# Paged attention inside a two-layer kernel: keys gathered transposed by page, values by indirect gathers, one subtraction moved

### Which function is being tuned?

```python
def _L1_cond_ref(x, Wq, Wk, Wv, Wo, q_norm_w, k_norm_w, k_cache, v_cache, block_table, cache_seqlens):
    q = jnp.einsum('bsd,ed->bse', x, Wq).reshape(bsz, seqlen, HQ, D)
    k = jnp.einsum('bsd,ed->bse', x, Wk).reshape(bsz, seqlen, HK, D)
    v = jnp.einsum('bsd,ed->bse', x, Wv).reshape(bsz, seqlen, HK, D)
    q = _rope(_rmsnorm(q, q_norm_w), pos)
    k = _rope(_rmsnorm(k, k_norm_w), pos)
    kc = k_cache[block_table].reshape(bsz, L, HK, D)     # block_table: [8, 16] page numbers, 0..63
    vc = v_cache[block_table].reshape(bsz, L, HK, D)
    k_all = jnp.concatenate([kc, k], axis=1)
    v_all = jnp.concatenate([vc, v], axis=1)
    scores = jnp.einsum('bqhd,bkhd->bhqk', q, k_all_rep) * SCALE     # heads repeated 4 times
    scores = jnp.where(valid, scores, -1e+30)
    probs = jax.nn.softmax(scores, axis=-1)
    o = jnp.einsum('bhqk,bkhd->bqhd', probs, v_all_rep)
    return jnp.einsum('bse,de->bsd', o, Wo)
```

### What does the change do?

The cached keys are stored in memory transposed inside each page, and 16 DMAs of 128 rows by 128 bytes bring them into one [128, 512] buffer, with the head dimension on the partitions. The transposition on TensorE and the wait for it go; ScalarE and VectorE read the high and low part from that buffer instead of from the PSUM bank. SP waits for the low part of the keys of step v ahead of the page loads of step v+2, instead of for the transposition and for the low part of the values. The values are rows of a table in memory, and POOL issues four indirect DMAs of 128 rows by 512 bytes in each step, between the reciprocal root and the normalisations, with a small copy of the row numbers ahead of them. The row numbers of all steps are computed once in the first layer by VectorE, and POOL issues the gathers of the first two steps at the end of the first layer. The subtraction that makes the low part of the next weights moves from POOL to VectorE, behind the first low part of the probabilities.

```diff
--- before.py
+++ after.py
...
@@ -165,11 +165,19 @@
 
     def load():
         for j, page in enumerate(pages, first):
-            sp.dma_start(kv[PSIZE * (j % PPT):PSIZE * (j % PPT + 1), j // PPT, :],
-                         t["kv"][bass.ds(hk, 1), bass.ds(page, 1)].rearrange("a b t n -> (a b t) n")
-                         ).then_inc(s_kv, 16)
+            sp.dma_start(kraw[:, PSIZE * j:PSIZE * (j + 1)],
+                         t["k_pages"][bass.ds(hk, 1), bass.ds(page, 1)].rearrange("a b d n -> (a b d) n")
+                         ).then_inc(s_k, 16)
 
     return load
+
+
+def gather_values(nc, t, rows, vraw, s_v):
+
+
+    for c in range(CT):
+        nc.gpsimd.indirect_dma_start(vraw[:, c, :], None, t["v_rows"],
+                                     bass.IndirectOffsetOnAxis(rows[:, c:c + 1], 0)).then_inc(s_v, 16)
 
 
 def first_layer(nc, sem_ctx, s_spare, t, shared, scratch):
...
@@ -330,7 +342,7 @@
                 if st.has(0, B):
 
                     u, quarter = divmod(st.value, B // 2) if st.fixed else (1, p)
-                    load_pages(nc, sp, t, shared, u, 0, shared.kv[u], shared.s_kv[u], NPP // 4 * quarter, NPP // 4)()
+                    load_pages(nc, sp, t, shared, u, 0, shared.kraw[u], shared.s_k[u], NPP // 4 * quarter, NPP // 4)()
                 if st.fixed and st.value == B - 1:
                     sp.wait_ge(s_tab[0], 32)
                     sp.wait_ge(s_st[0], 32)
...
@@ -517,6 +529,12 @@
                     nc.gpsimd.memset(shared.attn[:, x1_at:x1_at + 2 * DM], 0.0)
 
             run_steps(pool, 0, 4, B, END, body)
+            pool.wait_ge(s_rows_out, 1)
+            for u in two:
+                nc.gpsimd.tensor_copy(shared.rows[u][:, :], shared.row_table[:, u * CT:(u + 1) * CT]).then_inc(s_rows_out, 1)
+            pool.wait_ge(s_rows_out, 3)
+            for u in two:
+                gather_values(nc, t, shared.rows[u], shared.vraw[u], shared.s_v[u])
 
         @block.vector
         def _(dve):
...
@@ -576,6 +594,18 @@
                 last.then_inc(s_factor, 1)
 
             angles()
+            dve.wait_ge(s_pages, 16)
+            chain(nc.vector.tensor_copy(row_f[:, :], page_i[:, :]))
+            chain(nc.vector.tensor_scalar(quarter[:, :], tok[:, :], float(PSIZE), None, ALU.is_ge))
+            for g in range(2, PPT):
+                chain(nc.vector.scalar_tensor_tensor(out=quarter[:, :], in0=tok[:, :], scalar=float(g * PSIZE), in1=quarter[:, :],
+                                                     op0=ALU.is_ge, op1=ALU.add))
+            chain(nc.vector.tensor_scalar(row_f[:, :], row_f[:, :], quarter[:, :], float(PSIZE), ALU.subtract, ALU.mult))
+            chain(nc.vector.tensor_scalar(row_f[:, :], row_f[:, :], tok[:, :], None, ALU.add))
+            for hk in range(HK):
+                last = nc.vector.tensor_scalar(shared.row_table[:, hk * B * CT:(hk + 1) * B * CT], row_f[:, :],
+                                               float(hk * PAGES * PSIZE), None, ALU.add)
+            last.then_inc(s_rows_out, 1)
             for c in range(2, CH):
                 dve.wait_ge(s_w0_hi, c + 1)
                 at = slice(c * L0COLS, (c + 1) * L0COLS)
...
@@ -727,9 +758,8 @@
                 if st.has(0, STEPS) and st.has(2, STEPS):
                     b = st.number(lambda v: (v + 2) & (B - 1))
                     hk = st.number(lambda v: (v + 2) >> 3 & (HK - 1))
-                    load = load_pages(nc, sp, t, shared, b, hk, kv[p], s_kv[p])
-                    sp.wait_ge(ev["kc_put"], st.past())
-                    sp.wait_ge(ev["v_out"], st.past())
+                    load = load_pages(nc, sp, t, shared, b, hk, kraw[p], s_k[p])
+                    sp.wait_ge(ev["kc_lo"], st.past())
                     st.hold()
                     load()
 
...
@@ -780,8 +810,8 @@
 
                     if kt >= 2:
                         pe.wait_ge(ev[f"pt_lo_out{kt - 2}"], st.past(-1))
-                    elif st.has(0, STEPS):
-                        pe.wait_ge(ev["kn_lo" if kt else "kc_lo"], st.past())
+                    elif kt and st.has(0, STEPS):
+                        pe.wait_ge(ev["kn_lo"], st.past())
                     else:
                         pe.wait_ge(ev[f"pt_lo_out{4 - kt}"], st.past(-2))
                     bank = ring[kt % 2]
...
@@ -855,12 +885,6 @@
                     last.then_inc(ev["q_put"], 1)
                 if st.has(-1, STEPS):
                     values_product(KT - 2)
-                if st.has(1, STEPS):
-                    pe.wait_ge(s_kv[st.parity(1)], st.loads(1, NPP))
-                    pe.wait_ge(ev["pt_lo_out4"], st.past(-1))
-                    for c in range(CT):
-                        last = nc.tensor.transpose(ring[0][:, c * 128:(c + 1) * 128], kv[i1][:, c, 0:D], ident[:, :])
-                    last.then_inc(ev["kc_put"], 1)
                 if st.has(-1, STEPS):
                     values_product(KT - 1)
 
...
@@ -885,8 +909,9 @@
                     act.wait_ge(ev["wo_done"], st.past(-3))
                     nc.scalar.copy(o_hi[:, :], o_bank[:, :]).then_inc(ev["o_hi_out"], 1)
                 if st.has(0, STEPS):
-                    act.wait_ge(ev["kc_put"], st.past())
-                    nc.scalar.copy(kt_hi[:, 0:L], ring[0][:, :]).then_inc(ev["kc_hi"], 1)
+                    act.wait_ge(s_k[st.parity()], st.loads(0, NPP))
+                    act.wait_ge(ev["s_put3"], st.past(-1))
+                    nc.scalar.copy(kt_hi[:, 0:L], kraw[i0][:, :]).then_inc(ev["kc_hi"], 1)
                 if st.has(0, CHUNKS - AHEAD):
 
                     act.wait_ge(s_raw[st.parity()], st.loads())
...
@@ -970,13 +995,14 @@
                     nc.gpsimd.tensor_scalar(rms[i1][:, :], ssum[:, :], 1.0 / D, NORM_EPS, ALU.mult, ALU.add).then_inc(ev["ms"], 1)
                     pool.wait_ge(ev["ms"], st.past(1))
                     nc.gpsimd.tensor_tensor(rms[i1][:, :], rms[i1][:, :], half_neg[:, :], ALU.pow).then_inc(ev["rms_out"], 1)
-                if st.has(0, CHUNKS - AHEAD):
-                    pool.wait_ge(ev["w_hi_out"], st.past())
-                    at = st.number(lambda v: ((v + AHEAD) >> 3 & 1) * WCOLS + ((v + AHEAD) & (B - 1)) * WC)
-                    nc.gpsimd.tensor_tensor(w_lo[:, bass.ds(at, WC)], raw[i0][:, :],
-                                            w_hi[:, bass.ds(at, WC)].bitcast(F32), ALU.subtract).then_inc(ev["w_lo_out"], 1)
-                elif st.fixed and 0 <= st.value < STEPS:
-                    pool.sem_inc(ev["w_lo_out"], 1)
+                if st.has(0, STEPS) and st.has(2, STEPS):
+
+                    at = st.number(lambda v: (v + 2) * CT)
+                    nc.gpsimd.tensor_copy(rows[i0][:, :], row_table[:, bass.ds(at, CT)]).then_inc(ev["rows_out"], 1)
+                    pool.wait_ge(ev["rows_out"], st.past())
+                    pool.wait_ge(ev["v_out"], st.past())
+                    st.hold()
+                    gather_values(nc, t, rows[i0], vraw[i0], s_v[i0])
                 if st.has(0, STEPS):
 
                     for h in heads:
...
@@ -991,14 +1017,14 @@
                     last.then_inc(ev["norm"], 1)
                 if st.has(1, STEPS):
 
-                    pool.wait_ge(s_kv[st.parity(1)], st.loads(1, NPP))
+                    pool.wait_ge(s_v[st.parity(1)], st.loads(1, CT))
                     pool.wait_ge(ev["pv4"], st.past(-1))
                     pool.wait_ge(ev["vn_out"], st.past(1))
                     st.hold()
-                    nc.gpsimd.tensor_copy(v_hi[i1][:, 0:CT, :], kv[i1][:, :, D:2 * D])
+                    nc.gpsimd.tensor_copy(v_hi[i1][:, 0:CT, :], vraw[i1][:, :, :])
                     nc.gpsimd.tensor_copy(v_hi[i1][:, CT, :], vn[i1][:, :]).then_inc(ev["v_hi_out"], 1)
                     pool.wait_ge(ev["v_hi_out"], st.past(1))
-                    nc.gpsimd.tensor_tensor(v_lo[i1][:, 0:CT, :], kv[i1][:, :, D:2 * D],
+                    nc.gpsimd.tensor_tensor(v_lo[i1][:, 0:CT, :], vraw[i1][:, :, :],
                                             v_hi[i1][:, 0:CT, :].bitcast(F32), ALU.subtract)
                     nc.gpsimd.tensor_tensor(v_lo[i1][:, CT, :], vn[i1][:, :],
                                             v_hi[i1][:, CT, :].bitcast(F32), ALU.subtract).then_inc(ev["v_out"], 1)
...
@@ -1029,7 +1055,7 @@
                     output_lo()
                 if st.has(0, STEPS):
                     dve.wait_ge(ev["kc_hi"], st.past())
-                    nc.vector.tensor_tensor(kt_lo[:, 0:L], ring[0][:, :], kt_hi[:, 0:L].bitcast(F32), ALU.subtract).then_inc(ev["kc_lo"], 1)
+                    nc.vector.tensor_tensor(kt_lo[:, 0:L], kraw[i0][:, :], kt_hi[:, 0:L].bitcast(F32), ALU.subtract).then_inc(ev["kc_lo"], 1)
                     dve.wait_ge(ev["kn_hi"], st.past())
                     nc.vector.tensor_tensor(kt_lo[:, L:KEYS], ring[1][:, 0:S], kt_hi[:, L:KEYS].bitcast(F32),
                                             ALU.subtract).then_inc(ev["kn_lo"], 1)
...
@@ -1059,6 +1085,13 @@
```

(47 more changed lines are left out.)

### What does the profiler show before the change?

The page is one execution under the profiler, slowest core; times in us unless marked ns, Lnnn a source line. Parts: engine busy times, 40 slices in busy tenths (PEclk is TensorE's granted clock), DMA queues, the critical chain, the costliest instruction groups (busy, mean ns, idle before and its releaser), DMA issues. The chain is left out here.

```text
span 1285.4 us, 32391 instructions
## 1 busy us (share of the span) xinstructions
PE 1232.2 (96%) x7192; PEld 1062.4 (83%) x7192; DVE 866.9 (67%) x2139; ACT 750.5 (58%) x2018; POOL 736.3 (57%) x866
## 2 busy tenths in 40 slices
PE   5987999999999999999999999999999999999876
PEld 3766888888888888888888888888888888888664
DVE  5454777666777776667677666676776676777455
ACT  3323666666666666666666666666666666666342
POOL 3565655665565556655555666556556665555236
PEclk9997999999999999999999999999999999999989
DMA  7885333333333333333333333333333333332012
GB/s 266 273 294 174 108 118 118 118 120 121 98 104 119 118 118 118 122 106 97 116 118 118 119 121 112 99 110 118 118 118 119 122 99 101 118 118 80 1 34 98
DMA packets 97435, 156.58 MB, mean 122 GB/s; under 512 B 21881, under 2 KB 54778, under 8 KB 96386
## 3 DMA queue, kind: packets, MB, share of 16 engines
q1 hardware_dynamic: 97122, 156.12, 37.1%
q10 hardware_dynamic: 288, 0.19, 0.0%
HBM read 145.71 MB, written 10.51 MB: 122 GB/s over the span
## 5 line engine op out<-in xcount | busy, mean ns | idle before, releaser
L989 POOL TENSOR_SCALAR prob<-prob,rsum 128x640 f32<-128x640 f32 x256 | 201.7, 809 | 355.3 <-DVE rsum L1088 355.3
L880 ACT CAST pt_hi<-ring 128x512 fp32r<-128x512 f32 x320 | 187.9, 588 | 209.4 <-PE ring L789 209.4
L1017 DVE TENSOR_TENSOR pt_lo<-ring,pt_hi 128x512 fp32r<-128x512 f32 x320 | 220.4, 689 | 79.8 <-ACT pt_hi L880 74.0
L933 ACT ACTIVATE prob<-score,nbias,rms 128x640 f32<-128x640 f32 x256 | 236.3, 923 | 25.7 <-DVE nbias L1082 25.5
L1078 DVE CUSTOM_DVE_ANT_0 score<-slot,mask 128x640 f32<-128x640 f32 x256 | 208.5, 814 | 2.3 <-PE slot L820 2.3
L789 PE MATMUL ring<-ident,prob 128*128 128x128 f32 x1280 | 191.2, 272 | 0.0
L789 PEld LDWEIGHTS ring<-ident,prob 128*128 128x128 f32 x1280 | 157.0, 140 | 35.2 <-issue 0.2
L154 PE MATMUL slot<-w_hi,x1ts 128*128 (+1 forms) x512 | 179.2, 350 | 3.2 <-PEq L182 3.2
L156 PE MATMUL slot<-w_hi,x1ts 128*128 (+1 forms) x512 | 173.8, 339 | 0.0
L155 PE MATMUL slot<-w_lo,x1ts 128*128 (+1 forms) x512 | 172.6, 337 | 0.0
L965 POOL TENSOR_TENSOR qk_rot<-qk_cos,qk_sin 128x640 f32<-128x640 f32 x64 | 99.9, 1561 | 82.5 <-DVE qk_sin L1057 82.5
(11 more groups left out here) (160 smaller groups left out, 2568.0 us busy)
## 6 DMA issues: line engine op xcount, KB each, us to landing
kv<-in_kv SPq DMA_DIRECT2D x1024, 32.0 KB, 1.6
x1ts<-x1t_scratch SPq DMA_DIRECT2D x64, 512.0 KB, 3.3
mask<-mask_scratch SPq DMA_DIRECT2D x64, 320.0 KB, 4.3
raw<-in_weights SPq DMA_DIRECT2D x63, 320.0 KB, 3.9
rope<-rope_scratch SPq DMA_DIRECT2D x64, 256.0 KB, 4.1
wc<-in_adapter_w SPq DMA_DIRECT2D x8, 1024.0 KB, 5.4
x1t_scratch<-x1t SPq DMA_DIRECT2D x8, 512.0 KB, 4.8
raw_a<-in_weights SPq DMA_DIRECT2D x9, 320.0 KB, 6.1
```

What stands on the lines that cost most here:

```text
L880: nc.scalar.copy(pt_hi[u][:, :], ring[kt % 2][:, :]).then_inc(ev[f"pt_hi_out{kt}"], 1)
L933: nc.scalar.activation(prob[i0][:, h, :], score[h % 2][:, :], ACT.Exp, bias=nbias[:, h:h + 1], scale=rms[i0][:, h:h + 1], accum_out=psum_r ...
L989: last = nc.gpsimd.tensor_scalar(prob[i0][:, h, :], prob[i0][:, h, :], rsum[:, h:h + 1], 1.0, ALU.mult, ALU.mult)
L1017: nc.vector.tensor_tensor(pt_lo[u][:, :], ring[kt % 2][:, :], pt_hi[u][:, :].bitcast(F32), ALU.subtract).then_inc(ev[f"pt_lo_out{kt}"], 1)
```

### How fast was the old version?

| what | value |
|---|---|
| time, median of 3 runs | 1286.19 us (1286.07 to 1288.68) |
| the profiled execution, its own time | 1287.25 us |
| span of the profile | 1285.4 us |
| granted TensorE clock, mean | 0.985 of full speed |
| busy: TensorE, VectorE, ScalarE, POOL | 1232.2, 866.9, 750.5, 736.3 us |
| TensorE busy between 185 and 1145 us | 160.00 us in each of six stretches of 160 us |
| DMA share between 185 and 1145 us | 0.34 to 0.36 |
| first projection of a step, its key transposition (L747) | 603.19 and 606.19 us |
| page loads of one step on SP, 16 issues | 599.97 to 608.66 us, the next from 616.90 us |
| four other loads of SP in between | issued at 609.06, 609.69, 610.30, 610.89 us |
| VectorE idle before the accumulation at L1066 | 0.98 us |
| transposition of probabilities that needs the normalisation | 607.73 us |

### What was predicted before the run?

It took TensorE to bound the attention, with SP's serial loads a close second limit. The sum was 1286 - 8 (gain reaching the end) + 4 (row table and first gathers) = 1282 us, range 1265 to 1308.

### Faster or slower?

The kernel now needs 1.6% more time.

The changed kernel is slower: 1307.33 us (median, 1306.50 to 1307.95) against 1286.13 us (1285.08 to 1288.68) for the kernel before beside it. The ratio is 1.0161 with a 95% interval of 1.0144 to 1.0179. Timed a second time, on another occasion, it gave 1307.55 against 1287.24 us, ratio 1.0147 (1.0126 to 1.0168). The profiled execution took 1307.13 us, its span is 1305.3 us.

A forecast was written before the change was run, and what follows sets the result against it.

The forecast's parts named there:

- TensorE bounds the attention, and each of 64 steps loses 0.36 us.: Attention on TensorE: the removed key transpositions hold it 0.36 us a step, 23 us over 64 steps, most not reaching the end.
- SP takes 17.26 us for a step, its lag may grow to 10.9 us, and only 5.6 us of the gain can reach the end.: SP's state loads against TensorE's 17.17 us step: TensorE can end about 5.6 us earlier before SP sets the pace.
- SP's sixteen page issues stay, and a wait less gives 2 to 3 us.: SP's load stream in attention: sixteen page issues stay; one semaphore wait fewer may give 2 to 3 us more.
- strongest way to the other side: SP's page loads, 2048 rows of 128 bytes a step: 0.05 us more per issue, 0.8 us per step, ending near 1320 us.
- Eight gathers at the end of the first layer cost 2 us.: POOL, end of the first layer: eight added gathers were estimated to leave 2 us exposed.
- Row table and its load cost 2 us.: Start of the kernel: the added row table and its load were estimated at 2 us exposed.
- Four gathers in a step fit between reciprocal root and normalisation.: POOL ahead of the normalisations: 5.51 us idle plus 1.57 us freed hold four gathers if each takes under 2 us.
- The subtraction fits into 0.98 us of VectorE's idle time.: VectorE in each attention step: the subtraction moved from POOL fits into 0.98 us of idle time.

### Why was the prediction wrong?

The prediction was 1282 us, faster; measured were 1307.33 us, at the upper end of its range and on the other side. The main cause is two costs of the same size, 12.2 and 12.0 us, where the prediction had 2 us and a gain. Eight gathers placed ahead of the point where all engines meet start the attention 11.4 us later, and 0.8 us more goes by at a lower clock; with these gathers moved behind the point, and nothing else, the kernel took 1292.6 us, 0.4% more than the kernel before beside it instead of 1.6%, and the attention's first key transposition came 9.6 us earlier in the profile. (Another 3.9 us of that gain lie in the last layer, at a higher granted clock, and are not explained.) And SP, which issues all plain loads in one serial stream, sets the pace of 43 of the 63 steps with 17.45 us, 0.28 us more than TensorE had needed before the change, so that two thirds of the gain of 0.43 us for each step never come; with fixed page numbers, so that SP neither reads them nor works out the addresses from them, the kernel took 1277.8 us, 0.9% less than the kernel before. With both edits it took 1268.0 us, 1.5% less.

- *TensorE bounds the attention, and each of 64 steps loses 0.36 us.* Right in kind and somewhat small: while nothing else held it, a step fell from 17.17 to 16.74 us, by 0.43 us.
- *SP takes 17.26 us for a step, its lag may grow to 10.9 us, and only 5.6 us of the gain can reach the end.* Right. With fixed page numbers TensorE kept 16.74 to 16.77 us to the end. TensorE's step changed to SP's 17.45 us after 442.4 us; the next state load was issued at 453.1 us, 10.7 us behind the key transposition of that step. When only the rows of the page loads were made 512 bytes long, SP's step was 17.25 us and the attention ended 5.9 us sooner against its start than before the change.
- *SP's sixteen page issues stay, and a wait less gives 2 to 3 us.* This step failed. 128 rows of 128 bytes in place of 32 rows of 1 KB lengthened sixteen issues from 8.7 to 8.95 us and SP's step from 17.24 to 17.45 us; the wait that went gave nothing, since with rows of 512 bytes, and so with short issues, the step was 17.25 us as before. Over some 60 steps 0.2 us are about 12 us. The prediction named this as its strongest way to the other side and left it out of its sum. It gave 0.05 us for each issue; measured were 0.016 us (0.25/16), so the mechanism came at a third of the size that was given for it. The 1320 us that it named for 0.05 us do not follow from its own terms, which give about 1330 us: 60 steps of 0.8 us on 1286 us, less 5.6 and 2.5 us, plus 4 us.
- *Eight gathers at the end of the first layer cost 2 us.* This step failed too, and it is the term that was most off: 11.4 us. A single gather takes 1.25 us to the next one, and eight of them are 10 us. The prediction gave POOL room by the time it has inside a step, but ahead of a point where all engines meet no engine has room: POOL's last clearing ended 0.4 us ahead of the start of the attention already. Another 0.8 us was lost there at the lower granted clock.
- *Row table and its load cost 2 us.* Open. VectorE began its next work 2.0 us later (19.90 instead of 17.86 us). At the end of the first layer the profiled kernel was 0.7 us ahead, but six profiles with the row table lie between 1.7 us ahead and 4.7 us behind, and no run takes the row table out.
- *Four gathers in a step fit between reciprocal root and normalisation.* Right: they take 0.94 to 1.11 us each, about 5.9 us with the copy of the row numbers, and between 185 and 1145 us TensorE waited 0.5 us in all for the normalisation. Only in the first three steps did POOL's work come late; TensorE waited 3.3 us for it there, and these steps are 2.5 us longer together.
- *The subtraction fits into 0.98 us of VectorE's idle time.* It did not fit: it takes 1.88 us in the median. The profile lists no wait of TensorE for it, and no run moved it back.

The sum with measured terms is -6.9 us for the steps at TensorE's pace, +12.0 us for those at SP's pace, +2.5 us for the first steps and +12.2 us for the start, 19.8 us of the 19.9 us between the profiles.

### What carries over to other kernels?

When two engines have nearly the same serial step, take the time of both over many steps, ahead of making one faster: the difference of the steps tells how the lag grows, and the lag that the buffers allow tells when the pace changes hands. Work that fills an engine's idle time inside a loop costs its full length ahead of a point where all engines meet, so first loads belong behind it. A queue that issues loads one after another is an engine with a busy time of its own, even where the page of the profile shows no wait on it; the shape of its loads is part of that time.

### What did the hardware show that was not expected?

VectorE's subtraction over 640 columns, both inputs in SBUF, took 1.01 us at the least and 1.88 us in the median of 56, and POOL's scaling of five columns behind it rose from 0.20 to 0.65 us. The timeline of the changed kernel shows the overlap:

```profile
603.65 1.56 POOL L990 TENSOR_TENSOR qk_rot<-qk_cos,qk_sin 128x640 f32<-128x640 f32 x1 [0.89 <-DVE qk_sin L1083]
...
603.95 1.95 DVE L1091 TENSOR_TENSOR w_lo<-raw,w_hi 128x640 f32 x1
...
605.30 0.65 POOL L995 TENSOR_SCALAR rms<-ssum 128x5 f32<-128x5 f32 x1
```

VectorE starts while POOL's sum runs and ends 0.7 us after it; POOL's small scaling then ends at 605.95 us, just when VectorE does at 605.90 us. Each seems to stand while the other works. In 2 of the 56 steps VectorE started first, and there its subtraction took 1.01 and 1.04 us and POOL's sum 2.15 and 2.14 us instead of 1.56 us:

```profile
620.82 1.04 DVE L1091 TENSOR_TENSOR w_lo<-raw,w_hi 128x640 f32 x1
621.14 2.14 POOL L990 TENSOR_TENSOR qk_rot<-qk_cos,qk_sin 128x640 f32<-128x640 f32 x1
```

The Trainium skill, SBUF — State Buffer, section "SBUF: two separate sides", says that VectorE with two SBUF inputs and a GpSimd operation that reads SBUF share one pair of ports, locked by whichever starts first for the whole instruction. The trace agrees in kind: the later of the two was the one lengthened, 1.95 us where 1.01 us was the shortest, and 2.14 us where 1.56 us is usual. No run took the overlap away, so this is read from the order of starts inside one trace and not shown by a run.

TensorE had no matmul from about 99 us until the attention started, and both kernels start their first projections at a granted clock of 0.50, the level of 1.2 GHz. There the matmuls of 512 columns came every 0.43 us; at full clock they come every 0.23 us. The granted clock reads 0.50 between 102.6 and 105.8 us and 1.00 behind it in the kernel before, and 0.50 between 114.05 and 118.9 us and 1.00 behind it in the changed one. In the first of these stretches 8 matmuls ran and in the second 12; four more at 0.2 us each are 0.8 us. That is the difference from the first projection to the first key transposition, 13.75 us (114.05 to 127.8) instead of 12.97 us (102.63 to 115.6). The Trainium skill, TensorE: Matmul & The Clock Gate, section "What's actually happening", says that the lower clock is the state at rest and that activity releases it. The trace agrees: the clock was 0.50 while TensorE stood idle and 1.00 again after it had worked.
